# A two-layer transformer step: norm, gate logits and expert ranks made one loop step earlier, and query sums turned on TensorE

## The diff under test

- The query chunks are no longer added in pairs on VectorE (`TAKES` is empty). All five gated chunks of a tile are turned by TensorE, which adds them up in PSUM: 20 transposes a tile where there were 4.
- The transpose, gate logits, ranks and sigmoids of layer 1 belong to the end of layer 0: they are made for the next batch in the same step, beside the last heads of the attention. The ranks have their own tile `rk`; the half of the masks that the masked product reads is copied to `wins` at the start of the next step.
- The linear part of the residual (`x2T` by `wfold_s`) is made first, for all four tiles in one bank, and VectorE adds it to `xr` where ScalarE copied `xr` before; the final product starts with `zT`.
- Layer 0's stages are packed more closely: they end at a planned time of 106 instead of 139.6, and scatter, join, norm, transpose, gates and ranks follow from 107 to 125.2.

```diff
-TAKES = (1, 2, 3, 4)
+TAKES = ()
-A_KNOTS = ((0.0, 10.9), (0.438, 65.2), (0.458, 69.0), (1.0, 139.6))
-W_KNOTS = ((0.0, 24.0), (0.41, 69.7), (0.44, 74.9), (1.0, 136.2))
+A_KNOTS = ((0.0, 2.5), (0.438, 56.0), (0.458, 60.0), (1.0, 106.0))
+W_KNOTS = ((0.0, 15.0), (0.41, 60.0), (0.44, 65.0), (1.0, 105.0))
+JOIN_AT = 107.0
...
-    tail = [(LAST_TURN + 0.1, ("scat",)), (LAST_TURN + 0.2, ("join",)), (LAST_FIN + 0.1, ("ln",))]
+    tail = [(JOIN_AT, ("scat",)), (JOIN_AT + 1.0, ("join",)), (JOIN_AT + 2.0, ("ln",)), (JOIN_AT + 5.5, ("xT",)),
+            (JOIN_AT + 5.6, ("xTe",)), (JOIN_AT + 7.4, ("gates",))]
+    tail += [(JOIN_AT + 9.2 + 1.8 * d, ("rank", d)) for d in range(1, E)] + [(JOIN_AT + 18.2, ("sig",))]
...
-    add(1.0, "xT")
-    add(1.0, "xTe")
-    add(2.5, "gates")
-    for d in range(1, E):
-        add(0.7, "rank", d)
-    add(2.5, "sig")
+    add(1.0, "emb")
...
-        beat = pr[:, 1:3, :].rearrange("p a b -> p (a b)")
+        beat = vb[:, 0, :, :].rearrange("p a b -> p (a b)")
...
-        t_units = [("xT", "act"), ("gates", "dve"), ("si", "si")]
+        t_units = [("emb", "dve", 0), ("si", "si", 1)]
...
             def l1_gates():            # ScalarE
...
-                act.wait_ge(x1_free, 1)
-                act.activation(x1[:, :, :], xr[:, :, :], ACT.Copy).then_inc(x1_copied, 1)
...
+            def l1_emb():              # TensorE
+
+                bk = open_(TB, "emb")
+                for t in range(NT):
+                    mm = pe.matmul(bk[:, t * P:(t + 1) * P], x2T[:, t * P:(t + 1) * P], wfold_s[:, :], start=True, stop=True)
                 mm.then_inc(t_fill, 1)
                 bk = open_(TB, "si")
                 pe.matmul(bk[0:GT_ROW + SD, :], wst_s[:, :], x2T[:, :], start=True, stop=True).then_inc(t_fill, 1)
...
             def l1_fin(t):             # TensorE
-                pe.matmul(bk, x2T[:, ts], wfold_s[:, :], start=True, stop=False)
                 pe.wait_ge(zt_done, t + 1)
                 pe.wait_ge(*TB.was_read(f"z{t}"))
-                pe.matmul(bk, zT[:, 0, :], wor_s[:, 0, :], start=False, stop=False)
+                pe.matmul(bk, zT[:, 0, :], wor_s[:, 0, :], start=True, stop=False)
...
+            def l1_emb():              # VectorE
+                dve.tensor_copy(wins[:, :].rearrange("p (t n) -> p t n", t=NT),
+                                rk[:, :].rearrange("p (t k n) -> p t k n", t=NT, k=2)[:, :, 1, :]).then_inc(wins_ready, 1)
+
             def l1_state():            # VectorE
+
+                dve.wait_ge(x1_free, 1)
+                dve.wait_ge(*TB.filled("emb"))
+                dve.tensor_tensor(x1[:, :, :], xr[:, :, :], TB.bank("emb")[:, :].rearrange("p (t d) -> p t d", t=NT),
+                                  ALU.add).then_inc(t_dve, 1)
```

More of the change, by code:

```diff
@@ L58 @@
 A_LAG, Z_LAG, F_LAG = (D_LAG + 5, D_LAG + 6, D_LAG + 7), D_LAG + 8, D_LAG + 10
-N_LOADS, N_LOADS_M = 18, 5
+N_LOADS, N_LOADS_M, N_LOADS_2 = 18, 5, 5
 class Banks:
@@ L201, in first_stages @@
     return out
-LAST_TURN = dict((s, when) for when, s in l1_slots())[("turn", NT - 1)]
-LAST_FIN = dict((s, when) for when, s in l1_slots())[("fin", NT - 2)]
 def layers(nc, x, ddw, mixes, projw, gnw, gnb, qkr, wqn, wkn, wvn, won, nkT, nvT, null_token,
@@ L301, in layers @@
         sg = sb("sg", [P, NT * 2 * H * E])
-        wins = sb("wins", [P, NT * 2 * H * E])
+        rk = sb("rk", [P, NT * 2 * H * E])
+        wins = sb("wins", [P, NT * H * E])
         yg = sb("yg", [P, E * CW])
@@ L364, in layers @@
         cnt_s = ssem("cnt_s"); base_s = ssem("base_s"); x0_new = ssem("x0_new"); x1_new = ssem("x1_new")
-        x1_copied = ssem("x1_copied"); ln_s = ssem("ln_s")
+        wins_ready = ssem("wins_ready"); ln_s = ssem("ln_s")
         t_fill = ssem("t_fill"); t_act = ssem("t_act"); t_dve = ssem("t_dve")
@@ L392, in layers @@
             r_units += [(f"pt{g}", "act"), (f"vw{g}", "dve"), (f"o{g}", "act")]
-        r_units += [("scat", "dve")]
+        r_units += [("scat", "dve"), ("xT", "act"), ("gates", "dve")]
         RB = Banks(bank[5:7], r_fill, {"act": r_act, "dve": r_dve}, r_units)
         NBK = bank[7]
-        t_units = [("xT", "act"), ("gates", "dve"), ("si", "si")]
+        t_units = [("emb", "dve", 0), ("si", "si", 1)]
         y_units = []
@@ L514, in masked @@
             hs = slice(half * HALF, (half + 1) * HALF)
-            m4 = wins[:, :].rearrange("p (t k h e) -> p t k h e", t=NT, k=2, h=H)[:, t, 1, hs, :]
+            m4 = wins[:, :].rearrange("p (t h e) -> p t h e", t=NT, h=H)[:, t, hs, :]
             eng.tensor_tensor(
@@ L553, in _ @@
                 sp.dma_start(dst, src, allow_slow_non_contiguous=True).then_inc(p_ld, 16)
-            assert len(loads) == N_LOADS and len(loads_m) == N_LOADS_M
+            assert len(loads) == N_LOADS and len(loads_m) == N_LOADS_M and len(loads2) == N_LOADS_2
             for b in range(B):
@@ L597, in l0_load @@
                         x1_frees()
-                        sp.wait_ge(x1_copied, 1)
+                        sp.wait_ge(*TB.was_read("emb"))
                     sp.dma_start(xr[:, :, :], x[one].rearrange("a (t p) d -> p (a t) d", p=P)).then_inc(ld_x, 16)
@@ L783, in l1_att @@
                     gp.wait_ge(*TB.was_read(f"o{t}"))
+                    if t == 0:
+                        gp.wait_ge(wins_ready, 1)
                     if t > 0:
@@ L900, in l0_yTe, with l0_xTe, l0_gates @@
                 act.activation(lp[:, 1, :], NBK[:, :], ACT.Copy).then_inc(yT_read, 1)
[L902 to L906, removed]
+            def l0_xTe():
+                copy("xT", RB, x2T[:, :], RB.bank("xT")[:, :])
+            def l0_gates():
+                act.wait_ge(*RB.was_read("gates"))
                 act.activation(sg[:, :], zg[:, :], ACT.Exp, scale=-1.0).then_inc(ex_s, 1)
+            def l1_emb():
                 act.wait_ge(*TB.filled("si"))
@@ L952, in _ @@
                   ("l0", "exp"): l0_exp, ("l0", "ptne"): l0_ptne, ("l0", "pte"): l0_pte, ("l0", "oe"): l0_oe,
-                  ("l0", "yTe"): l0_yTe, ("l1", "xTe"): l1_xTe, ("l1", "gates"): l1_gates,
+                  ("l0", "yTe"): l0_yTe, ("l0", "xTe"): l0_xTe, ("l0", "gates"): l0_gates, ("l1", "emb"): l1_emb,
                   ("l1", "chunk"): l1_chunk, ("l1", "att"): l1_att, ("l1", "ze"): l1_ze}
@@ L1035, in p_scan_weights @@
                 pe.wait_ge(*PB.was_read("ws9"))
+                pe.wait_ge(p_ld2, 16 * N_LOADS_2)
             def p_picked():
@@ L1167, in l0_scat, with l0_xT, l0_gates @@
                 mm.then_inc(r_fill, 1)
-            def l1_xT():
-                bk = open_(TB, "xT")
+            def l0_xT():
+                bk = open_(RB, "xT")
+                pe.wait_ge(ln_s, 4 + NEWTON)
                 for t in range(NT):
                     mm = pe.transpose(bk[:, t * P:(t + 1) * P], xn2[:, t, :], ident[:, :])
[L1173 to L1177, removed]
+                mm.then_inc(r_fill, 1)
+            def l0_gates():
+                bk = open_(RB, "gates")
+                pe.wait_ge(*RB.was_read("xT"))
                 n = 2 * H * E
@@ L1290, in _ @@
                   ("l0", "pt"): l0_pt, ("l0", "vw"): l0_vw, ("l0", "o"): l0_o, ("l0", "scat"): l0_scat,
-                  ("l1", "xT"): l1_xT, ("l1", "gates"): l1_gates, ("l1", "chunk"): l1_chunk,
+                  ("l0", "xT"): l0_xT, ("l0", "gates"): l0_gates, ("l1", "emb"): l1_emb, ("l1", "chunk"): l1_chunk,
                   ("l1", "att"): l1_att, ("l1", "turn"): l1_turn, ("l1", "z"): l1_z, ("l1", "fin"): l1_fin}
@@ L1559, in l0_ln, with l0_gates @@
                 for t in range(NT):
-                    dve.tensor_scalar(xn2[:, t, :], xr[:, t, :], mv[:, t, 0:1], ly[:, t:t + 1],
-                                      ALU.subtract, ALU.mult)
+                    last = dve.tensor_scalar(xn2[:, t, :], xr[:, t, :], mv[:, t, 0:1], ly[:, t:t + 1],
+                                             ALU.subtract, ALU.mult)
+                last.then_inc(ln_s, 1)
             NG = NT * 2 * H
             z3 = zg[:, :].rearrange("p (n e) -> p n e", e=E)
[L1566 to L1570, removed]
+            w3 = rk[:, :].rearrange("p (n e) -> p n e", e=E)
+            def l0_gates():
+                dve.wait_ge(*RB.filled("gates"))
+                dve.tensor_scalar(zg[:, :], RB.bank("gates")[:, 0:NG * E], Z_HI, Z_LO, ALU.min, ALU.max).then_inc(r_dve, 1)
                 dve.tensor_copy(w3, rank0[:, :].unsqueeze(1).broadcast_to((P, NG, E))).then_inc(rank_s, 1)
-                dve.wait_ge(*TB.was_read("gates"))
+                dve.wait_ge(*RB.was_read("gates"))
                 for d in range(1, E):
@@ L1580, in beats, with l0_rank @@
                 return beat[:, first:first + NG * (E - d)].rearrange("p (n e) -> p n e", e=E - d)
-            def l1_rank(d):
+            def l0_rank(d):
                 n = E + 2 * (d - 1)
@@ L1594, in l1_rank, with l0_sig @@
                     dve.reciprocal(sg[:, :], sg[:, :]).then_inc(sig_s, 1)
-            def l1_sig():
+            def l0_sig():
```

(8 more changed lines are left out.)

## The program it belongs to

```python
# layer 0
xn = layernorm(x)
x = x + L0_attn(xn) + L0_ffn(xn)    # token shift, lerps, a scan over 16 heads; routed attention of 4 groups

# layer 1
xn = layernorm(x)
def L1_attn(x):                      # a linear embedding and an 8-wide gated state
    combined = x @ W_in + b_in
    embed, state_in = combined[..., :128], combined[..., 128:]
    gate = sigmoid(combined @ W_g + b_g)
    states = scan(lambda s, g, i: g * s + (1 - g) * i, gate, state_in)
    return concat([embed, states]) @ W_out + b_out

def L1_ffn(x):                       # 8 heads, 5 experts, the best 3 of 5, head width 64
    ss, sd = sigmoid(x @ Ws), sigmoid(x @ Wd)          # (b, t, 8, 5)
    ms, md = topk_mask(ss, 3), topk_mask(sd, 3)
    q5, k5, v5 = x @ Wq, x @ Wk, x @ Wv                # (b, t, 8, 5, 64) each
    q = sum_over_experts(q5 * (sd * md))
    k = sum_over_experts(k5 * (ss * ms))
    v = sum_over_experts(v5 * (ss * ms))
    out = softmax(q * scale @ k.T) @ v
    return sum_over_experts((out @ Wo[e]) * md[e])
x = x + L1_attn(xn) + L1_ffn(xn)
```

## Where the time went without the edit

| what | value |
|---|---|
| median of 3 (lowest, highest) | 1850.04 us (1849.85, 1856.38) |
| the profiled execution: time, span | 1855.1 us, 1853.3 us |
| granted TensorE clock, mean | 0.92 |
| TensorE matmul, busy | 1557.5 us, 84% |
| VectorE, busy | 1345.8 us, 73% |
| ScalarE, busy | 559.6 us, 30% |
| GpSimd, busy | 841.1 us, 45% |
| the chain that ended last | TensorE 51%, VectorE 27%, issue 13%, GpSimd 4% |

### Its profile

One profiled execution on the slowest core, in us unless ns is written; L12 is line 12 of the kernel. 1 busy time (PEld: TensorE's weight loads), 2 busy tenths in 40 slices (PEclk: granted clock), 3 DMA queues, 4 the chain that ended last, 5 costly groups with the idle time before them and its releaser, 6 DMA issues.

```text
span 1853.3 us, 22536 instructions
## 1 busy us (share of the span) xinstructions
PE 1557.5 (84%) x8050; PEld 936.7 (51%) x8050; DVE 1345.8 (73%) x2186; ACT 559.6 (30%) x1237; POOL 841.1 (45%) x505
## 2 busy tenths in 40 slices
PE   4785898978889688988989788897879889798898
PEld 2473354653556344663546535564446635465355
DVE  6734988669775788658886697757886588766855
ACT  1211213531154201632135311542016321352144
POOL 0322564336633385335643366333853356433532
PEclk8666899989999898998999899998999989999999
DMA  8410210011100301002100111003000021100000
GB/s 289 135 46 29 68 39 30 1 43 39 46 24 1 81 23 35 12 13 68 39 30 1 43 39 46 24 1 81 23 23 24 13 69 30 39 1 6 1 1 7
DMA packets 36076, 72.48 MB, mean 39 GB/s; under 512 B 6017, under 2 KB 19538, under 8 KB 34290
## 3 DMA queue, kind: packets, MB, share of 16 engines
q1 hardware_dynamic: 35954, 70.84, 13.3%
HBM read 59.88 MB, written 10.94 MB: 38 GB/s over the span
## 4 chain that ended last, share of the span: by engine, by line
PE 51%; DVE 27%; issue 13%; POOL 4%; ACT 2%; SPq 1%; DMA 1%; POOLq 0%; DVEq 0%; another core or an unknown queue 0%; ACTq 0%
PE bank L1223 11%; PE bank L1189 9%; PE bank L1245 6%; DVE yg L1648 5%; PE bank L1230 5%; PE bank L1100 3%; DVE vb L1442 2%; POOL vv L777 2%; PE bank L1156 2%; PE bank L1165 2%; DVE nmax L1670 1%; PE bank L1147 1%; PE bank L1107 1%; PE bank L1116 1%; DVE yg L1657 1%
## 5 line engine op out<-in xcount | busy, mean ns | idle before, releaser
L1189 PE MATMUL bank<-wqkv_s,x2T 128*128 128x512 f32 x960 | 484.8, 630 | 123.7 <-DVE yg L1648 83.9
L1189 PEld LDWEIGHTS bank<-wqkv_s,x2T 128*128 128x128 f32 x960 | 173.3, 198 | 334.9 <-DVE yg L1648 161.5
L1223 PE MATMUL bank<-kz,qT 128*128 128x512 f32 x512 | 281.5, 632 | 38.4 <-DVE yg L1648 31.6
L1670 DVE TENSOR_REDUCE nmax<-bank 128x1 f32<-128x512 f32 x256 | 175.3, 688 | 165.2 <-PE bank L1223 162.9
L516 POOL TENSOR_TENSOR yg<-oo,wins 128x1280 f32<-128x1280 f32 x56 | 140.1, 2520 | 341.7 <-DVE oo L1696 334.6
L1648 DVE TENSOR_TENSOR yg<-bank,sg 128x512 f32<-128x512 f32 x336 | 224.0, 682 | 45.4 <-PE bank L1189 30.7
L835 ACT ACTIVATE pt<-bank 128x512 f32<-128x512 f32 x256 | 153.2, 598 | 255.2 <-PE bank L1230 252.8
L777 POOL TENSOR_TENSOR vv<-vv,yg 128x512 f32<-128x512 f32 x88 | 126.3, 1435 | 169.4 <-DVE yg L1648 163.8
L1230 PEld LDWEIGHTS bank<-ident,pr 128*128 128x128 f32 x1024 | 129.7, 144 | 132.5 <-issue 123.6
L941 ACT ACTIVATE pr<-bank,nmax 128x512 f32<-128x512 f32 x256 | 175.5, 686 | 57.6 <-DVE nmax L1670 56.5
L777 POOL TENSOR_TENSOR oo<-oo,yg 128x512 f32<-128x512 f32 x88 | 118.6, 1347 | 97.4 <-DVE yg L1648 90.4
(11 more groups left out here) (246 smaller groups left out, 2393.6 us busy)
## 6 DMA issues: line engine op xcount, KB each, us to landing
vb<-v_scratch SPq DMA_DIRECT2D x32, 512.0 KB, 5.0
rb<-r_scratch SPq DMA_DIRECT2D x32, 512.0 KB, 6.5
rb<-pos_scratch SPq DMA_DIRECT2D x8, 1024.0 KB, 4.6
wqkv_s<-in_wqkv_dram SPq DMA_DIRECT2D x1, 3840.0 KB, 11.8
xT_scratch<-ax SPq DMA_DIRECT2D x9, 256.0 KB, 2.1
xTp<-xT_scratch SPq DMA_DIRECT2D x9, 256.0 KB, 9.3
v_scratch<-vb SPq DMA_DIRECT2D x8, 256.0 KB, 2.8
r_scratch<-rb SPq DMA_DIRECT2D x8, 256.0 KB, 2.4
```

Source lines behind the costliest of these rows:

```text
L1189: pe.matmul(bk[:, :], x2T[:, t * P:(t + 1) * P], wqkv_s[:, kind, e, :], start=True, stop=True)\
L1223: pe.matmul(bk[:, :], qT[:, h // 2, t * P:(t + 1) * P], kz[:, h % 2, h // 2, :], start=True, stop=True)\
L1670: dve.tensor_reduce(nmax[:, a:a + 1], YB.bank(f"s{a}")[:, :], X, ALU.max, negate=True)\
```

## Expected

TensorE was taken as nearly always busy, stopped by step boundaries and VectorE in the chunk stage. Per step -5 -2 -7 +7 +4 +1 = -2, another -4: -6 times 7 is -42 us, some 3 in the last batch; 1805 us (1775 to 1836).

## Measured

Slower: a run takes 5.0% more time than it did.

The changed kernel took 1944.34 us (median of 4 runs, 1936.20 to 1951.15) against 1849.94 us before: a ratio of 1.050, 95% interval 1.0451 to 1.0548. It is slower by 5%.

What follows compares the result with a forecast made beforehand.

Steps and rivals of the forecast that it cites:

- about 1 us more: Attention's last heads, each step: they lose the first layer's work that filled their gaps, net of denser filling earlier; +1 us.
- The scatter, +4 us a step: End of the step: the scatter's 3.74 us no longer fills the wait for the last masked product; +4 us.
- Another -4 us: Each step: less competition between VectorE and GpSimd adds, and reciprocal and ranks in attention, where VectorE has room; -4 us.
- A start without gates, -7 us a step: Step boundary: chunks and gating start some 12 us earlier; TensorE gets about 5 us less idle, 2 us less low-clock matmuls.
- The first batch's gates: Prologue and last stage: these gates move into the former and leave the latter, which cancels.
- Some 3 us more: Last batch, after the seven loop steps: some 3 us go.
- 7 us more of transposes: TensorE, each batch: 64 more transposes, up to 9.8 us by the attention's rows, overlapped nearer 7 us.
- 7 us less of waiting for pair adds: Chunk stage: 128 query chunk adds, 18.5 us of VectorE a batch, go; about 7 us of TensorE idle time comes back.
- The worst case: Whole kernel: not faster if TensorE is the real limit and transposes and unfilled last heads eat everything; about 1852 us.

## Looking back

### Why the prediction was wrong

The prediction was 1805 us (1775 to 1836), faster; measured were 1944.34 us, slower by 5%.

**The main cause is the closer packing of layer 0 beside the attention.** Alone, on the kernel before, it took 1972.17 us (ratio 1.0616, 1.0562 to 1.0669), more than the whole change costs. A loop step grew from 216.2 to 233.4 us (mean of seven). The packing puts more of layer 0's work among the attention's heads, and both VectorE and TensorE pay for it: each head needs its maximum from VectorE before ScalarE's exponential and TensorE's next products, VectorE works in order, and TensorE was already busy without a break in most heads.

Two parts account for most of it. With the last step of the group norm's root and the product behind it put before the scaling of the first tile's output instead of after it, nothing else moved, the packed kernel fell from 1972.17 to 1922.60 us (ratio 1.0616 to 1.0336). That part is VectorE holding up the heads: in the four heads around the place TensorE was idle 4.1 us before the move and 0.0 us after it. With scatter, join and norm alone put back behind the attention it fell to 1929.67 us (1.0373). That part is of two kinds: the scatter is 3.74 us of TensorE's own work in heads where TensorE is busy 15.56 of 15.89 us, and join and norm are VectorE's, between two maxima, with TensorE idle 2.85 us. If the two runs add up, they are 2.8 and 2.4 of the packing's 6.2 points; they were not combined. The remaining point was not taken apart; heads 0 to 4, which take 3.9 us more a step, are where a part of it may lie, and no run shows it.

Step by step:

- **The closer packing, "about 1 us more" a step.** The prediction said that the last heads lose the first layer's work that filled their gaps, and put this at about 1 us, after what denser filling earlier gives back; with 4 us for the scatter, the packing stood in the sum at 5 us. This is the step that failed: the packing alone made a step 17.2 us longer. In the whole change the attention stage grew from 89.1 to 109.8 us in one step: TensorE's idle time from 5.5 to 17.5 us, and its busy time by 8.8 us, of which 3.7 us are the scatter and the rest falls to 7 other matmuls and a lower clock (0.96 to 0.92). The last heads lost nothing with the packing alone (heads 28 to 31 took 7.6 us against 11.3); the loss lies in heads 0 to 4, 8 to 16 and 20 to 28. So the denser filling earlier did not give time back: it is where time was lost.
- **The scatter, +4 us a step.** Right in size for the attention, where it took 3.74 us, but the end of the step, which lost it, became 1 to 2 us shorter (13.1 us before, 11.0 to 12.3 us after).
- **Another -4 us, for less competition between VectorE and GpSimd and for reciprocal and ranks in the attention, where VectorE has room.** Wrong in sign for the part in the attention. VectorE was idle about a third of that stage, but a busy share tells nothing of what stands in front of a maximum. The packing brought new meetings with GpSimd: two products of 0.225 us took 2.33 and 2.25 us beside its masked products, ScalarE waited 4.95 us and TensorE 4.09 us. One meeting of the kernel before went away in exchange, a shift that took 2.25 us instead of 0.195 us. Two rank additions of 192 columns took 2.11 and 2.37 us beside a later pair of masked products, where they took 1.30 and 0.36 us before, and with the ranks there heads 28 to 31 took 10.4 us, not 7.6. The Trainium skill, page "SBUF — State Buffer", section "Who interferes with whom", says that a VectorE instruction with two SBUF inputs contends with a GpSimd instruction that reads SBUF, that the ports they share are an exclusive lock, and that the order of issue decides who waits. The trace agrees: the first masked product started 0.09 us before the first of the two small products, 2.33 us is one masked product's own length, and the maxima, whose one large input lies in PSUM, never took over 0.693 us in the changed kernel, those beside masked products among them.
- **A start without gates, -7 us a step.** The first gating did come 8.7 us earlier in the step, but almost nothing was kept. Packing and turned sums without the gates took 1933.60 us (ratio 1.0408), the whole change 1944.34 us; a step of either is 228 us, mean of seven. In the third step the stretch before the first gating fell by 8.6 us against the kernel without the gates (20.4 to 11.8), while the chunk stage grew by 3.7 us (90.9 to 94.6) and the attention stage by 3.3 us (106.5 to 109.8). In the attention the reciprocal (2.14 us) and the ranks then stood among the maxima; why the chunk stage grew was not taken apart.
- **The first batch's gates, which move into the prologue and leave the last stage: taken to cancel.** They did not: the loop starts 11.9 us later, and the last stage gave back 3.6 us. Some 3 us more were forecast for the pair adds of the last batch, but with the turned sums alone the last stage took 159.9 us against 157.2.
- **The turned sums: 7 us more of transposes, 7 us less of waiting for pair adds.** Right. With the turned sums alone TensorE's busy time in the chunk stage rose by 6.3 us and its idle time fell by 7.0 us; the kernel took 1841.23 us, ratio 0.9925 (0.9896 to 0.9954), about 2 us less a step (1499.4 against 1513.3 us for seven). The worst case was tied to this step, TensorE as the real limit, and gave 1852 us; it was the wrong danger, and the measured time lies far above it.

In short: the change contains one small gain, the turned sums, and lays a packing over it that costs six points.

### What to carry to other kernels

When work is moved beside a latency chain that alternates between engines, cost it by what it puts in front of each link on the in-order engine, not by the engine's idle share: here VectorE had a third of the stage free and still kept TensorE waiting, 4.09 us at one block. Ask too whether the engine that limits the new place has a gap there at all: the scatter's 3.74 us went into heads where TensorE was already busy throughout. Look at which long GpSimd operations run at the new place, since a small VectorE product with both inputs in SBUF can take as long as they do, as here 2.33 us for 0.225; moving one such block ahead of a single operation gave 2.8 points of the time before (1.0616 to 1.0336). Split a bundled change by its constants first: the one part that looked like mere timing was the one that cost.

### What was not expected of the hardware

A VectorE product of 128x64 took 2.33 us instead of 0.225 us beside a masked product of GpSimd, a factor of ten, and a shift with a single SBUF input 2.25 us instead of 0.195 us, while the maxima, which read PSUM, kept 0.69 us beside them. At this place the wait was also paid in clock: after TensorE's 4.09 us of standing still the granted clock was 0.83 over the next 10 us, that is, part of it at the lower level (1.2 GHz) though TensorE was busy all through; with the block moved it stayed at 1.00 there. The Trainium skill, page "TensorE: Matmul & The Clock Gate", section "What's actually happening", describes the clock as one that is at half after idling and is released by activity, and the rows agree. Over the whole run the move gained idle time and not clock: TensorE was busy 1591.8 us with the packing alone and 1589.5 us with the block moved, and the mean granted clock was 0.90 in both.
